# Row maxima taken negated, residual stages moved, and a tail in another order, in an eight-core attention and mixture-of-experts kernel

### What does this kernel compute?

```
# first layer: 16 heads of 16 channels, 4 key/value heads, a window of 128 keys and 4 sink keys
x = layernorm(x + attention_a(x) @ Wo.T)              # no weights, no bias
# second layer
a = attention_b(layernorm(x, ln1_w, ln1_b))           # 16 heads of 128, biases, rotary, causal softmax
h = x + a                                             # a includes @ wo + bo
z = layernorm(h, ln2_w, ln2_b)
raw = softmax(z @ w_gate); top 2 of 4; comb = softmax(top values), else 0
m = sum_e comb[:, e] * (gelu(z @ we1[e] + be1[e]) @ we2[e] + be2[e])
out = layernorm(x + h + m)
```

### What does the change do?

The row maximum is taken of the negated scaled scores, as a minimum, so that `max_job` writes what the exponential needs as its bias, and the 32 negations go. The stages of the residual rows move from step 12 to step 16, the addition of `bo` from step 18 to step 20, and the last routing stage of tile 0 one step later. In the tail, tile 1's routing is no longer interleaved with tile 0's last layernorm: VectorE does its first four stages behind the routing, and GpSimd the other six. TensorE transposes the routing weights ahead of tile 1's second product and multiplies the biases ahead of its third, and VectorE adds the biases ahead of the third mix; the three products lie in three banks.

```diff
@@ -112,6 +112,8 @@
 LN_COUNT, LNX_COUNT = 10, 8
 
 LNO_COUNT = 8
+
+O_POOL_FROM = 4
 N_ROUTE, R_SHIFTED, R_GAP = 15, 1, 12
 
 
@@ -218,8 +220,8 @@
         wide = w_hi[:, WIDE_AT * WCH:(WIDE_AT + 3) * WCH].rearrange("p (i n) -> p i n", i=3)
         wide_masks, ident4 = [wide[:, tile, :] for tile in range(TT)], wide[:, 2, :]
         probs_b = in_arena(ARENA_B, "probs", "p (i n) -> p i n", i=NPROBS_B)
-        rows_b = sb("rows_b", [P, 4, NPROBS_B])
-        row_max_b, neg_max_b, row_sum_b, row_inv_b = (rows_b[:, i] for i in range(4))
+        rows_b = sb("rows_b", [P, 3, NPROBS_B])
+        neg_max_b, row_sum_b, row_inv_b = (rows_b[:, i] for i in range(3))
         pt_b = [sb(f"pt_b{i}", [P, T]) for i in range(2)]
         ot_halves = sb("ot_halves", [P, 2 * NOT * P], F32R)
         ot_hi, ot_lo = ([ot_halves[:, (NOT * n + i) * P:(NOT * n + i + 1) * P] for i in range(NOT)] for n in range(2))
@@ -267,9 +269,9 @@
         out_bank = [o_bank if j % 2 == 0 else qk_bank if j == H + 1 else y_bank[1 - JOBS[j][0]] for j in range(NJ)]
 
         down_at = [[(y_bank[0], 0), (y_bank[0], C), (y_bank[1], 0), (y_bank[1], C)],
-                   [(s_bank[0], 0), (s_bank[0], C), (s_bank[1], 0)]]
+                   [(s_bank[0], 0), (s_bank[1], 0), (t_bank, 0)]]
         last_down = [o_bank, qk_bank]
-        down_with = [[2, 2, 4, 4], [2, 2, 3]]
+        down_with = [[2, 2, 4, 4], [1, 2, 3]]
 
         (k_in, q_in, masks_in, ident_in, x_in, wo_a_in, consts_in, cols_in, rows_in, moe_in, be2_in) = (sem(n) for n in (
             "k_in", "q_in", "masks_in", "ident_in", "x_in", "wo_a_in", "consts_in", "cols_in", "rows_in", "moe_in", "be2_in"))
@@ -289,8 +291,8 @@
             sem(n) for n in ("xt_psum", "ht_act", "ht_dve", "ht_lo_done"))
         v_proj, v_done = sem("v_proj"), sem("v_done")
         qk_proj, rope_done, rot_done = sem("qk_proj"), sem("rope_done"), sem("rot_done")
-        scores_b, masked_b, neg_b, exp_b, inv_b, probs_act, probs_pool = (
-            sem(n) for n in ("scores_b", "masked_b", "neg_b", "exp_b", "inv_b", "probs_act", "probs_pool"))
+        scores_b, masked_b, exp_b, inv_b, probs_act, probs_pool = (
+            sem(n) for n in ("scores_b", "masked_b", "exp_b", "inv_b", "probs_act", "probs_pool"))
         pt_psum_b, pt_done_b, pv_b, ot_hi_done, ot_lo_done, o_proj = (
             sem(n) for n in ("pt_psum_b", "pt_done_b", "pv_b", "ot_hi_done", "ot_lo_done", "o_proj"))
         h_done, h2t_psum, h2t_act, h2t_dve, logits_psum = (
@@ -454,6 +456,8 @@
                 pool.memset(comb_rows, 0.0).then_inc(comb_zeroed, 1)
                 pool.memset(last_root[:, 4:5], 4.0 * EPS).then_inc(eps_done, 1)
                 add_x(1)
+                for n in range(O_POOL_FROM, LN_COUNT):
+                    layernorm_stage(pool, n, 0, mix[:, 0, :], mix[:, 0, :], ln["o", 0], ln_done["o"], dve_passed)
 
             @block.scalar
             def _(act):
@@ -510,9 +514,9 @@
 
                 def exp_job(j):
                     i, n = j % NPROBS_B, P * (JOBS[j][0] + 1)
-                    act.wait_ge(neg_b, j + 1)
+                    act.wait_ge(masked_b, j + 1)
                     act.activation(probs_b[:, i, 0:n], probs_b[:, i, 0:n], ACT.Exp, bias=neg_max_b[:, i:i + 1],
-                                   scale=SCALE_B, accum_out=row_sum_b[:, i:i + 1]).then_inc(exp_b, 1)
+                                   scale=-1.0, accum_out=row_sum_b[:, i:i + 1]).then_inc(exp_b, 1)
 
                 def normalise(j):
 
@@ -737,14 +741,8 @@
                         dve.wait_ge(pt_psum_b, j - NPROBS_B + 1)
                     dve.wait_ge(scores_b, j + 1)
                     dve.sem_inc(dve_passed, 1)
-                    dve.tensor_tensor_reduce(probs_b[:, i, 0:n], s_bank[j % 2][:, 0:n], mask_b[:, keys(tile)], 1.0, MASKED,
-                                             ALU.add, ALU.max, row_max_b[:, i:i + 1]).then_inc(masked_b, 1)
-
-                def negate_job(j):
-                    i = j % NPROBS_B
-                    dve.wait_ge(masked_b, j + 1)
-                    dve.tensor_scalar(neg_max_b[:, i:i + 1], row_max_b[:, i:i + 1], -SCALE_B, None, ALU.mult)\
-                       .then_inc(neg_b, 1)
+                    dve.tensor_tensor_reduce(probs_b[:, i, 0:n], s_bank[j % 2][:, 0:n], mask_b[:, keys(tile)], -SCALE_B, -MASKED,
+                                             ALU.add, ALU.min, neg_max_b[:, i:i + 1]).then_inc(masked_b, 1)
 
                 def row_inverse(j):
                     i = j % NPROBS_B
@@ -842,6 +840,8 @@
                     dve.wait_ge(down_done, tile * E + down_with[tile][e])
                     if e:
                         dve.wait_ge(mixed, tile * E + e)
+                        if tile and e == 2:
+                            dve.wait_ge(bias_added, 1)
                     else:
                         dve.wait_ge(route, N_ROUTE * (tile + 1))
                         dve.wait_ge(*((xh_done, TT) if tile else (bias_done, E)))
@@ -853,7 +853,7 @@
                 def mix_last(half):
 
                     dve.wait_ge(half_down, half + 1)
-                    dve.wait_ge(bias_added, 1)
+                    dve.wait_ge(mixed, TT * E - 1)
                     part = slice(half * P, half * P + P)
                     dve.scalar_tensor_tensor(out=mix[:, 1, part], in0=last_down[half][:, 0:P], scalar=comb[:, 1, E - 1:E],
                                              in1=mix[:, 1, part], op0=ALU.mult, op1=ALU.add).then_inc(half_mixed, 1)
@@ -880,7 +880,7 @@
                 def add_biases():
 
                     dve.wait_ge(bias_psum, 1)
-                    dve.wait_ge(mixed, TT * E - 1)
+                    dve.wait_ge(mixed, E + 2)
                     dve.tensor_tensor(mix[:, 1, :], y_bank[1][:, 0:C], mix[:, 1, :], ALU.add).then_inc(bias_added, 1)
 
                 def layernorm_o(tile, n):
@@ -929,8 +929,10 @@
                         if 0 <= n < TT * LNX_COUNT:
                             layernorm_x1(n // LNX_COUNT, n % LNX_COUNT)
                         n = STAGES_PER_STEP * (s - ROUTE_AT) + k - ROUTE_OFFSET
-                        if 0 <= n < N_ROUTE:
+                        if 0 <= n < N_ROUTE - 1:
                             route_step(0, n)
+                        if s == TILT_AT + 1 and k == STAGES_PER_STEP - 1:
+                            route_step(0, N_ROUTE - 1)
 
                     tail(0)
                     if 0 <= s - LAG_NORM < NJ:
@@ -941,8 +943,6 @@
                     if 0 <= s < NJ:
                         max_job(s)
                     tail(2)
-                    if 0 <= s < NJ:
-                        negate_job(s)
                     if 0 <= s - LAG_SPLIT < NJ:
                         split_ot_low(s - LAG_SPLIT)
                     if s != 0 and s + LEAD_ROPE < H:
@@ -966,14 +966,16 @@
                 for n in range(R_SHIFTED + 1):
                     route_step(1, n)
                 mix_expert(0, 2)
+                for n in range(R_SHIFTED + 1, N_ROUTE - 1):
+                    route_step(1, n)
                 mix_expert(0, 3)
-                for n in range(R_SHIFTED + 1, N_ROUTE):
-                    route_step(1, n)
-                    if n - R_SHIFTED <= LN_COUNT:
-                        layernorm_o(0, n - R_SHIFTED - 1)
-                for e in range(E - 1):
-                    mix_expert(1, e)
+                route_step(1, N_ROUTE - 1)
+                for n in range(O_POOL_FROM):
+                    layernorm_o(0, n)
+                mix_expert(1, 0)
+                mix_expert(1, 1)
                 add_biases()
+                mix_expert(1, 2)
                 for half in range(2):
                     mix_last(half)
                 layernorm_last()
@@ -1254,6 +1256,8 @@
                         pe.wait_ge(h_done, TT)
                     if tile and e == 0:
                         pe.wait_ge(masked_b, NJ)
+                    if tile and e == 2:
+                        pe.wait_ge(route, N_ROUTE + R_SHIFTED + 1)
                     if tile and e == E - 1:
                         for half in range(2):
                             for c in range(KC):
@@ -1365,11 +1369,11 @@
                 gate(1)
                 for e in range(E):
                     expert_up(1, e)
-                for e in (0, 1):
-                    expert_down(1, e)
+                expert_down(1, 0)
                 transpose_comb()
+                expert_down(1, 1)
+                weigh_biases()
                 expert_down(1, 2)
-                weigh_biases()
                 expert_down(1, 3)
 
 
@@ -1383,14 +1387,14 @@
 V1_AT = [-3, -1, 12, 13]
 O_SPLIT_AT = -1
 H_AT = H - 1 + LAG_O + 1
-HB_AT = H + 2
+HB_AT = H + 4
 LN_H_AT, STAGES_PER_STEP = H_AT + 1, 4
 H2T_AT = LN_H_AT + -(-LN_COUNT // STAGES_PER_STEP)
 GATE_AT = H2T_AT + 1
 ROUTE_AT = GATE_AT + 1
 ROUTE_OFFSET = STAGES_PER_STEP - 1 - R_SHIFTED
 BIAS_AT = NJ
-X1_AT = 12
+X1_AT = H
 UP2_AT = NJ + 2
 EXP_AT, TILT_AT = ROUTE_AT, ROUTE_AT + (R_GAP + ROUTE_OFFSET) // STAGES_PER_STEP
```

### What does the profiler show before the change?

How to read it: one execution, slowest core, us unless ns; L and a number is a source line. 1 busy time by engine, 2 the same in 40 slices (tenths; PEclk the granted TensorE clock), 3 DMA queues, 4 the chain that set the end, 5 groups by cost and what they waited for, 6 DMA issues and landing times.

```text
span 144.2 us, 2982 instructions; the slowest of 8 cores (143.0 to 144.2 us)
## 1 busy us (share of the span) xinstructions
PE 133.3 (92%) x929; PEld 105.9 (73%) x929; DVE 95.3 (66%) x378; ACT 86.7 (60%) x254; POOL 77.0 (53%) x98
## 2 busy tenths in 40 slices
PE   5997999999999999998999999899999998999950
PEld 3465754433689999988989987678888887989940
DVE  1031993117763686989889898766986277687883
ACT  4049167874698212658457469877666378795640
POOL 3019999345797976898977978233543133020000
PEclk9999999999999888899999999999999999999997
DMA  3999799932567740000000001996000000000101
GB/s 103 215 266 317 202 281 269 303 116 73 122 177 162 174 101 0 5 0 0 2 5 0 2 0 17 280 276 234 0 5 2 0 0 5 2 0 0 36 7 36
DMA packets 6912, 13.68 MB, mean 95 GB/s; under 512 B 880, under 2 KB 1904, under 8 KB 6640
## 3 DMA queue, kind: packets, MB, share of 16 engines
q1 hardware_dynamic: 6464, 13.09, 32.7%
q10 hardware_dynamic: 432, 0.39, 1.2%
HBM read 13.22 MB, written 0.26 MB: 93 GB/s over the span
## 4 chain that ended last, share of the span: by engine, by line
PE 79%; DVE 6%; DMA 6%; ACT 4%; issue 3%; SPq 1%; POOL 0%; ACTq 0%; DVEq 0%
PE s_bank L1153 9%; DMA stage<-w_b_dram 6%; PE t_bank L1164 5%; PE qk_bank L120 4%; PE o_bank L1183 3%; PE y_bank L120 3%; PE y_bank L122 3%; PE y_bank L121 3%; PE qk_bank L121 3%; PE qk_bank L122 3%; PE v_bank L120 3%; PE v_bank L122 3%; PE v_bank L121 3%; PE v_bank L1061 3%; PE y_bank L1183 3%
## 5 line engine op out<-in xcount | busy, mean ns | idle before, releaser
L408 POOL TENSOR_TENSOR w_lo<-stage,w_hi 128x512 fp32r<-128x512 f32 x24 | 30.1, 1284 | 17.1 <-ACT w_hi L466 17.0
L537 ACT ACTIVATE pt_b<-t_bank 128x128 f32<-128x128 f32 (+1 forms) x32 | 10.5, 328 | 18.5 <-PE t_bank L1164 18.4
L422 POOL TENSOR_TENSOR arena<-arena,rows_b 128x256 f32<-128x256 f32 x16 | 9.9, 620 | 20.0 <-DVE rows_b L752 20.0
L514 ACT ACTIVATE arena<-arena,rows_b 128x128 f32<-128x128 f32 (+1 forms) x32 | 14.5, 454 | 6.2 <-DVE rows_b L746 6.0
L729 DVE SCALAR_TENSOR_TENSOR qk_ring<-qk_bank,cols,consts 128x256 f32<-128x256 f32 x32 | 13.3, 476 | 5.1 <-PE qk_bank L122 5.1
L433 POOL TENSOR_TENSOR rot<-qk_ring 128x384 f32<-128x384 f32 x16 | 16.2, 1013 | 0.0
L740 DVE CUSTOM_DVE_ANT_0 arena<-s_bank,consts 128x128 f32<-128x128 f32 (+1 forms) x32 | 11.3, 354 | 6.4 <-PE s_bank L1153 3.2
L415 POOL TENSOR_TENSOR w_lo<-stage,w_hi 128x256 fp32r<-128x256 f32 x16 | 11.7, 734 | 6.8 <-ACT w_hi L473 6.7
L466 ACT ACTIVATE w_hi<-stage 128x512 fp32r<-128x512 f32 x24 | 13.8, 627 | 2.1 <-DMA stage<-w_b_dram 2.0
L729 DVE SCALAR_TENSOR_TENSOR qk_ring<-v_bank,cols,consts 128x256 f32<-128x256 f32 x32 | 13.2, 475 | 0.0
L1164 PE MATMUL t_bank<-consts,arena 128*128 128x128 f32 x48 | 11.5, 294 | 1.1 <-ACT arena L521 0.5
(11 more groups left out here) (278 smaller groups left out, 393.3 us busy)
## 6 DMA issues: line engine op xcount, KB each, us to landing
stage<-w_b_dram SPq DMA_DIRECT2D x32, 256.0 KB, 4.5
arena<-w_moe_dram SPq DMA_DIRECT2D x2, 1024.0 KB, 10.6
qk_ring<-rows_dram SPq DMA_DIRECT2D x1, 640.0 KB, 4.7
consts<-consts_dram SPq DMA_DIRECT2D x1, 456.0 KB, 6.1
arena<-xt_dram SPq DMA_DIRECT2D x1, 256.0 KB, 3.4
arena<-w_a_dram SPq DMA_DIRECT2D x1, 256.0 KB, 5.5
xs<-x_dram SPq DMA_DIRECT2D x1, 256.0 KB, 5.1
arena<-w_out_a_dram SPq DMA_DIRECT2D x1, 256.0 KB, 5.3
```

What stands on the lines that cost most here:

```text
L408: pool.tensor_tensor(w_lo[:, region(c)], stage[c % NSTAGE][:, :], w_hi[:, region(c)].bitcast(F32), ALU.subtract).then_inc(w_lo_done, 1)
L514: act.activation(probs_b[:, i, 0:n], probs_b[:, i, 0:n], ACT.Exp, bias=neg_max_b[:, i:i + 1], scale=SCALE_B, accum_out=row_sum_b[:, i:i + ...
```

### How long did it take before?

| | |
|---|---|
| time, median of 3 runs | 145.93 us (145.9 to 146.17) |
| the profiled execution | 146.07 us, span of its slowest core 144.2 us |
| spans of the eight cores | 143.0 to 144.2 us |
| busy in the span: TensorE products, VectorE, ScalarE, GpSimd | 92%, 66%, 60%, 53% |
| chain that ended last | TensorE 79%, VectorE 6%, DMA 6%, ScalarE 4% |
| TensorE waits between 45 and 129 us | 1.5 us |
| GpSimd's 128x256 multiplication (`normalise`), mean | 620 ns |
| VectorE's negation, each of 32 | 142 to 155 ns |
| TensorE's granted clock, mean of the slowest core | 0.974 |

### What was predicted before the run?

The prediction took TensorE to bound the loop over the 32 jobs. Drain 0.2, loop before it 0.3 and tail 0.3 us sum to 0.8 us: 145.93 - 0.8 = 145.1 us, range 144.5 to 145.8 us.

### What happened to the run time?

New time over old: 0.9855, so faster.

The kernel after took 143.91 us (143.77 to 144.05), the kernel before 145.92 us on the same chip: ratio 0.9855, 95% interval 0.9842 to 0.9867, 2.0 us faster. The forecast was 145.1 us, 0.8 us faster.

The account below looks back on a forecast made before the run.

Parts of the forecast that it names:

- TensorE is the bound in the loop, its waits sum to 1.5 us: Loop over the 32 jobs: TensorE sets the time, and its waits there sum to 1.5 us.
- Most of the 32 negations lie beside the path: Loop over the 32 jobs: most negations, 0.15 us each, and the moved residual stages lie beside the path.
- The drain 0.2 us: Drain of the last jobs: without the negation between row maximum and exponential, 0.2 us less, mostly from a 0.4 us wait.
- The loop before it 0.3 us: Loop ahead of the drain, where VectorE serves rotation, residual and softmax: 0.3 us less waiting, between 0 and 0.8 us.
- The tail 0.3 us: Tail: biases enter during the third product, so the first half's last mix follows at once, 0.3 us earlier.
- The rival, GpSimd's stages ending too late: Tail: GpSimd's six normalisation stages, each over 1 us, delay tile 0's store; time near 146.6 us, chance of slower 0.08.

### Why was the prediction wrong: VectorE's occupied time, not TensorE's, set every second step while queries and keys were rotated?

The main cause of the 2.0 us (2.5 us on a second chip) is that the 32 negations are gone. On the second chip, with them gone alone, the kernel took 142.98 us where the kernel before took 144.94 us, and the loop from the first row maximum to the addition of the attention took 67.32 us in place of 69.41 us. The prediction had the direction, the tail and the drain right. It mis-sized the loop, because it took the listed waits of TensorE for all that TensorE waits.

**"TensorE is the bound in the loop, its waits sum to 1.5 us."** This is the step that failed. From it followed that most negations lie beside the path and that the loop ahead of the drain gains 0.3 us, 0.8 us at most. But the loop became 1.92 us shorter, more than all the listed waits. A product's row lasts into the time in which the next one could have started: in the kernel before, two products of 0.39 us together, started at 71.98, reach to 72.37 us, and the next product, at 72.38, counts as following at once. In the kernel after, the same row of 0.39 us is followed after 0.24 us. So 0.16 us of waiting for VectorE's rotation lay under a busy row, and in no list of TensorE's waits. The same place comes at every second job while queries and keys are rotated. The Trainium skill's Perfetto Trace Analysis, section Identifying the Most-Contended Engine, says that the busy share of matmuls is not a good measure of how near TensorE is to its limit, since they are pipelined, and names the weight loads beside it. The trace agrees: 2.30 us of 2.30 us busy for matmuls, while the weight loads show a gap of 0.18 us at that place.

**"Most of the 32 negations lie beside the path."** A negation, of 0.15 us, stood between the row maximum and the next work of VectorE, and held that work back by 0.19 us: it started 0.12 us after the maximum's read-out, and the next operation 0.07 us after it. While queries and keys are rotated, the rotation behind it releases TensorE's next projection. The step from one row maximum to the next, at each job with an odd number from 5 to 11, fell from 2.30 to 2.12 us; the steps between them stayed at 3.00 us. With the negations gone alone, on the second chip, jobs 0 to 4 gave 0.59 us and jobs 4 to 11 gave 0.75 us, jobs 11 to 16 took 0.16 us back, and jobs 16 to 31 gave 0.74 us and the drain 0.19 us. TensorE's starts gained 0.39 to 0.40 us at one projection and 0.16 to 0.22 us at each of four later ones; from job 16 on the gain comes in pieces of at most 0.17 us, whose waits were not isolated.

**Occupied time or latency.** An operation of the same size, put back into the kernel after where the negation had been, with a result that nobody reads, took 143.81 us against 142.31 us: 1.4 us of loop went back, and jobs 4 to 11 took 18.19 us, as with the negations. So of the 2.1 us about 1.4 us were time of VectorE; the other 0.7 us stayed gained. Of those, 0.2 us lie in the drain, where the exponential starts earlier, and 0.2 us in jobs 0 to 4, where a later exponential delays ScalarE's copies of weights, GpSimd's work on them and with it one projection, for which TensorE waited 0.5 us. What the rest, in jobs 28 to 31, is made of was not isolated.

**"The drain 0.2 us."** Right in size: from the last row maximum to the addition of the attention 5.89 us became 5.70 us. The wait of 0.4 us for GpSimd's normalised rows, out of which most of it was to come, is not in the list of the kernel after; with the negations gone alone it was still 0.3 us.

**"The loop before it 0.3 us", in part from the moved residual stages.** This term is the one that was mis-sized, by a factor of about six: 1.92 us of loop less the drain's 0.2 us is 1.7 us. And the moved stages were not its source: with them moved alone the kernel took 144.84 us against 144.94 us, ratio 1.0001 (0.9986 to 1.0015). Jobs 28 to 31 gained 0.22 us and jobs 11 to 16 gained 0.06 us, but jobs 16 to 20, where the residual stages now sit, lost 0.22 us.

**"The tail 0.3 us."** Right, in the trace: from tile 1's first expert product to the last mix 7.88 us became 7.58 us, in every kernel with the new tail and in none with the old. As forecast, the biases are added ahead of the third mix, and the last mix starts as the third ends. By time it was not told apart from nothing when the tail alone was changed (ratio 0.9998, 0.9971 to 1.0025).

**The rival, GpSimd's stages ending too late.** It didn't come: the stages started 0.37 to 0.44 us apart, and the last one took 1.22 us; together they ran from 134.27 to 137.48 us, and tile 0's store was issued at 137.50 us, 2.5 us before VectorE's last operation ended at 139.97 us.

**The two chips.** On the first chip TensorE's granted clock was low for a part of the time between 45 and 60 us, before and after: the windows read a mean of 0.83 to 0.90 of the full 2.4 GHz there, which is between the two levels of 1.2 and 2.4 GHz. On the second chip it was 1.00. Jobs 0 to 4 gained 0.26 us on the first chip and 0.59 us on the second, which is most of the difference between 2.0 and 2.5 us. The dies of the first chip tell why. The die with the lower mean (0.83 on one die before, 0.84 to 0.85 on the other after) took 8.18 to 8.21 us for jobs 0 to 4 before and 8.06 to 8.13 us after, a gain of about 0.1 us. The die with the higher mean (0.89 to 0.90, before and after) took 7.93 to 7.97 and 7.39 to 7.56 us, a gain of 0.4 to 0.6 us. The slowest core, which sets the time, lay on the first kind of die in both profiled executions. So where TensorE's products are slower, they take most of the time that VectorE gives back; no run changed the clock alone.

### What carries over to other kernels?

Don't take a busy row of TensorE for a TensorE that waits for nothing: compare the starts of the same pair of matmuls elsewhere, or look at the weight loads' gaps. Where two engines hand work back and forth at every step, count everything that the second one does between its input and what it releases; here a one-column operation that waited for the one before it cost 0.19 us, with a row of 0.15 us. Count the engines further down as well: here a later exponential delayed copies of weights, and through them a projection. To split occupied time from latency, put back an operation that nobody waits for.

### What did the runs show of the hardware that was not expected?

A 128x1 operation of 0.15 us that uses the maximum of the instruction before cost VectorE 0.19 us, counted from the start of the maximum's read-out to the start of the operation behind. GpSimd took 0.26 to 0.34 us for the layernorm's 128x1 stages, started 0.37 to 0.44 us apart, where VectorE took 0.21 to 0.27 us in the kernel before. For the 128x256 normalisation with two column operands it took 1.22 us where VectorE took 0.41 us:

```profile
135.45 0.34 POOL L131 TENSOR_SCALAR ln_work<-ln_work 128x1 f32<-128x1 f32 x1
135.89 0.26 POOL L136 TENSOR_SCALAR ln_work<-ln_work 128x1 f32<-128x1 f32 x1
136.26 1.22 POOL L162 TENSOR_SCALAR stage<-stage,ln_work 128x256 f32<-128x256 f32 x1
```

That is twice GpSimd's 0.62 us for a multiplication of 128x256.
